# Twelve of sixteen projection tiles inside the last quarter of attention 1, slot rows requested two blocks ahead, and bounds in 64-row tiles

## What was changed

For layer 1, the LoRA product of quarters 0 to 2 and the projection of tiles 0 to 11 are cut into parts of four or five matmuls, placed one every 2.35 units behind the values of the last quarter's units, in banks 6 and 7, with VectorE's residual sums, statistics and copies beside them; ScalarE makes the reciprocal deviation of four tiles at once. Tiles 12 to 15 stay after the attention. The gate weights take the place of a constant that is no longer needed and load earlier, as does the row of the bias. After the attention, odd tiles are copied by VectorE instead of ScalarE. The bounds of layer 0 are applied with 64-row tiles, the added rows being zero. The rows of block j + 2, not j + 1, are requested in block j.

```diff
     nege16 = np.zeros((128, NH, 128), np.float32)
     for h in range(NH):
-        for q in range(4):
-            nege16[32 * q + h, h, :] = -1.0
+        for q in range(2):
+            nege16[64 * q + h, h, :] = -1.0
...
-        T1P = place(88, "T1P", [16, T])
+        T1P = place(124, "T1P", [16, T])
+
+        WG = CSEL
         WS2L = place(134, "WS2L", [16, D])
-        WG = place(94, "WG", [128, NC * (NE + 1)])
-        BPR = place(48, "BPR", [128, D], F32)
+        BPR = place(128, "BPR", [128, D], F32)
...
+                if w == 3 and l == 0:
+                    sp_rows(E)
-
-
-        def sp_rows(E, l):
-            att_last(E, l)
-            if l:
-                E.dma_start(out=BPR[:, :], in_=dram["r_bp1"]).then_inc(ld_bp.sem, ld_bp.tick("r", 16))
-            else:
-                E.dma_start(out=GLN[:, :], in_=dram["r_ln2g"]).then_inc(ld_p0.sem, ld_p0.tick("g", 16))
-                E.dma_start(out=BBA[:, :], in_=dram["r_ln2b"]).then_inc(ld_p0b.sem, ld_p0b.tick("b", 16))
+                if w == 2 and l:
+
+                    E.dma_start(out=BPR[:, :], in_=dram["r_bp1"]).then_inc(ld_bp.sem, ld_bp.tick("r", 16))
+
+
+        def sp_rows(E):
+            att_last(E, 0)
+            E.dma_start(out=GLN[:, :], in_=dram["r_ln2g"]).then_inc(ld_p0.sem, ld_p0.tick("g", 16))
+            E.dma_start(out=BBA[:, :], in_=dram["r_ln2b"]).then_inc(ld_p0b.sem, ld_p0b.tick("b", 16))
 
...
+
+
+        LORA_AT, PART_AT, T1P_AT, HALF_AT, STAT_AT, RQ_AT, NMQ_AT = {}, {}, {}, {}, {}, {}, {}
+        u3_ = UNITS.index((NT - 1, 0, 0))
+        for w_ in range(NT - 1):
+            LORA_AT[u3_ + 2 + 2 * w_] = w_
+            T1P_AT[u3_ + 3 + 2 * w_] = w_
+        for n_ in range(48):
+            i_ = u3_ + 9 + int(n_ * 2.35)
+            t_, p_ = n_ // 4, n_ % 4
+            PART_AT[i_] = (t_, p_)
+            if p_ % 2:
+                HALF_AT[i_ + 1] = (t_, p_ // 2)
+            if p_ == 3:
+                STAT_AT[i_ + 2] = t_
+                if t_ % 4 == 3:
+                    RQ_AT[i_ + 3] = t_ // 4
+                    NMQ_AT[i_ + 4] = t_ // 4
 
...
-                        r = slice(hi * 64, hi * 64 + 32)
+                        r = slice(hi * 64, hi * 64 + 64)
                         h = 2 * pr + hi
...
+                if l and i in LORA_AT:
+                    pe_lora_p(E, LORA_AT[i], 6 + LORA_AT[i] % 2)
+                if l and i in PART_AT:
+                    pe_proj_part(E, *PART_AT[i], 6)
 
...
+                if l and i in RQ_AT:
+                    act_rstd4(E, RQ_AT[i])
 
         def dve_att(E, l):
...
+                if l:
+                    if i in T1P_AT:
+                        dve_t1p(E, T1P_AT[i], 6 + T1P_AT[i] % 2)
+                    if i in PART_AT and PART_AT[i][1] == 0:
+                        dve_scaled1(E, PART_AT[i][0])
+                    if i in HALF_AT:
+                        dve_proj_half(E, *HALF_AT[i], 6)
+                    if i in STAT_AT:
+                        E.wait_ge(pj_e.sem, pj_e.at(1, STAT_AT[i], "x", 1))
+                        dve_stats(E, "p1", STAT_AT[i], XR(STAT_AT[i]))
+                    if i in NMQ_AT:
+                        dve_shift4(E, NMQ_AT[i])
...
-            att_last(E, 1)
-            E.dma_start(out=WG[:, :].rearrange("p (c e) -> p c e", c=NC),
+            E.wait_ge(qn_pe.sem, qn_pe.at(1, NT - 1, NC - 1))
+            E.dma_start(out=WG[:, 0:NC * (NE + 1)].rearrange("p (c e) -> p c e", c=NC),
                         in_=dram["wg"].rearrange("(c p) e -> p c e", p=128)).then_inc(w_gate.sem, w_gate.tick("g", 16))
 
...
+        def pe_lora_p(E, w, b):
+            bank_free(E, b)
+            E.wait_ge(w_lp.sem, w_lp.at("p"))
+            E.wait_ge(at_n.sem, at_n.at(1, w, NC - 1, "o"))
+            for c in range(NC):
+                i = E.matmul(PS[b][0:16, :], GSCRB[:, c * 16:(c + 1) * 16], XBC(c)[:, sl_(w)], start=c == 0, stop=c == NC - 1)
+            i.then_inc(lo_pe.sem, lo_pe.tick(("p", w)))
+            bank[b] = (lo_v, ("p", w))
+
+        def pe_proj_part(E, i, part, b):
+
+            h = part // 2
+            if part == 0:
+                E.wait_ge(w_p.sem, w_p.at(1))
+            if part % 2 == 0:
+                bank_free(E, b + h)
+            for c in range((part % 2) * 4, (part % 2) * 4 + 4):
+                E.matmul(PS[b + h][:, :], XBC(c)[:, i * 128:(i + 1) * 128],
+                         WBP[:, c * D + h * TQ:c * D + (h + 1) * TQ], start=c == 0, stop=False)
+            if part % 2:
+                E.wait_ge(lo_v.sem, lo_v.at("p", i // 4))
+                E.matmul(PS[b + h][:, :], T1P[:, i * 128:(i + 1) * 128], WS2L[:, h * TQ:(h + 1) * TQ],
+                         start=False, stop=True).then_inc(pj_pe.sem, pj_pe.tick((1, i, h)))
+                bank[b + h] = (pj_e, (1, i, "x", h))
+
         def pe_proj1(E):
-            E.wait_ge(at_n.sem, at_n.at(1, NT - 1, NC - 1, "o"))
-            E.wait_ge(w_lp.sem, w_lp.at("p"))
-            for w in range(NT):
-                b = 4 + w % 2
-                bank_free(E, b)
-                for c in range(NC):
-                    i = E.matmul(PS[b][0:16, :], GSCRB[:, c * 16:(c + 1) * 16], XBC(c)[:, sl_(w)], start=c == 0, stop=c == NC - 1)
-                i.then_inc(lo_pe.sem, lo_pe.tick(("p", w)))
-                bank[b] = (lo_a, ("p", w))
-            E.wait_ge(w_p.sem, w_p.at(1))
             E.wait_ge(w_gate.sem, w_gate.at("g"))
-            for i in range(NTT + 4):
-                if i < NTT:
-                    b = (i % 2) * 2
-                    bank_free(E, b)
-                    bank_free(E, b + 1)
-                    if i % 4 == 0:
-                        E.wait_ge(lo_a.sem, lo_a.at("p", i // 4))
-                    for h in range(2):
-                        for c in range(NC):
-                            E.matmul(PS[b + h][:, :], XBC(c)[:, i * 128:(i + 1) * 128],
-                                     WBP[:, c * D + h * TQ:c * D + (h + 1) * TQ], start=c == 0, stop=False)
-                        k = E.matmul(PS[b + h][:, :], T1P[:, i * 128:(i + 1) * 128], WS2L[:, h * TQ:(h + 1) * TQ],
-                                     start=False, stop=True)
-                    k.then_inc(pj_pe.sem, pj_pe.tick((1, i)))
-                    bank[b] = bank[b + 1] = (pj_e, (1, i, "x"))
-                k = i - 2
-                if 0 <= k < NTT:
+            for k in range(NTT + 2):
+                if k == 2:
+                    pe_lora_p(E, 3, 5)
+                for at, i in ((2, 12), (3, 13), (5, 14), (7, 15)):
+                    if k == at:
+                        for part in range(4):
+                            pe_proj_part(E, i, part, (i % 2) * 2)
+                if k < NTT:
                     pe_turn(E, "p1", k, xn(k), 6 + k % 2)
-                k = i - 4
-                if 0 <= k < NTT:
-                    pe_gate(E, k)
-                if i in (NTT + 1, NTT + 2):
-                    pe_hidden_shared(E, ("A", 0, 0), i - NTT - 1, i - NTT)
+                    if k % 2:
+                        bank[7] = (ln_2, ("p1", k))
+                if k >= 2:
+                    pe_gate(E, k - 2)
+                if k in (NTT - 1, NTT):
+                    pe_hidden_shared(E, ("A", 0, 0), k - NTT + 1, k - NTT + 2)
+
+        def rows_of(q, k):
+            return LNM[:, 0:64].rearrange("p (t k) -> p t k", k=4)[:, q * 4:q * 4 + 4, k]
+
+        def act_rstd4(E, q):
+            E.wait_ge(ln_v.sem, ln_v.at("p1", "mv", q * 4 + 3))
+            E.activation(rows_of(q, 2), rows_of(q, 1), AF.Ln, bias=CEPS[:, 0:1]).then_inc(ln_a.sem, ln_a.tick())
+            E.wait_ge(ln_a.sem, ln_a.n)
+            E.activation(rows_of(q, 2), rows_of(q, 2), AF.Exp, scale=-0.5).then_inc(ln_a.sem, ln_a.tick(("p1", "rq", q)))
+
+        def dve_shift4(E, q):
+            E.wait_ge(ln_a.sem, ln_a.at("p1", "rq", q))
+            E.scalar_tensor_tensor(rows_of(q, 3), rows_of(q, 0), -1.0, rows_of(q, 2), ALU.mult, ALU.mult).then_inc(
+                ln_v.sem, ln_v.tick(("p1", "nmq", q)))
 
         def act_proj1(E):
-            for w in range(NT):
-                E.wait_ge(lo_pe.sem, lo_pe.at("p", w))
-                E.activation(T1P[:, sl_(w)], PS[4 + w % 2][0:16, :], AF.Copy, scale=2.0).then_inc(lo_a.sem, lo_a.tick(("p", w)))
-            for i in range(NTT + 3):
-                if i < NTT:
-                    act_rstd(E, "p1", i)
-                k = i - 1
-                if 0 <= k < NTT:
-                    act_norm(E, "p1", k, xn(k), XR(k))
-                k = i - 3
-                if 0 <= k < NTT:
-                    act_take(E, "p1", k, 6 + k % 2)
+            for k in range(NTT + 1):
+
+                if k == 0:
+                    E.wait_ge(at_o.sem, at_o.at(1, len(UNITS) - 1))
+                if k == 4:
+                    E.wait_ge(at_n.sem, at_n.at(1, NT - 1, NC - 1, "o"))
+                if k == 7:
+                    E.wait_ge(pj_pe.sem, pj_pe.at(1, NTT - 1, 1))
+                if k == 8:
```

(82 more changed lines are left out.)

## What the kernel has to compute

```python
# layer 0
x = _layernorm(x + attn0(x))          # attn0 ends in a layer norm; 16 heads of 64
x = _layernorm(x + ffn0(x))
# layer 1
def lora_linear(x, w, b, la, lb):
    return x @ w + b + 2.0 * (x @ la @ lb)
q, k, v = split(lora_linear(x, w_attn, b_attn, la_attn, lb_attn))
k, v = fake_quant(k), fake_quant(v)
out = softmax(causal(q @ k.T / 8)) @ v
x = _layernorm(x + lora_linear(out, w_proj, b_proj, la_proj, lb_proj))
gates = softmax(x @ Wg.T); scores, inds = top_k(gates, 2)
y = sum_k scores_k * expert_inds_k(x)             # silu(x Wgate) * (x Wup), then Wdown
y = y + sigmoid(x @ Wsg.T) * shared(x)
out = _layernorm(x + y)
```

## Baseline

| | us |
|---|---|
| time, median of 3 runs (lowest to highest) | 2997.43 (2966.77 to 3116.11) |
| the profiled execution's own time | 2974.19 |
| its span on the slowest core (all cores 2890.7 to 2972.5) | 2972.5 |
| TensorE matmuls busy | 2510.2 (84%) |
| ScalarE busy | 1400.2 (47%) |
| VectorE busy | 1304.7 (44%) |

### Its profile

The page is one execution under the profiler, slowest core; times in us unless marked ns, Lnnn a source line. Parts: engine busy times, 40 slices in busy tenths (PEclk is TensorE's granted clock), DMA queues, the critical chain, the costliest instruction groups (busy, mean ns, idle before and its releaser), DMA issues.

```text
span 2972.5 us, 43966 instructions; the slowest of 8 cores (2890.7 to 2972.5 us)
## 1 busy us (share of the span) xinstructions
PE 2510.2 (84%) x15108; PEld 1177.8 (40%) x15108; DVE 1304.7 (44%) x1952; ACT 1400.2 (47%) x2076; POOL 225.5 (8%) x226
## 2 busy tenths in 40 slices
PE   4889999995699999979988988685878889687876
PEld 2433333332344444433322322232445666445554
DVE  3547543227685287255475432272212222122238
ACT  4635778992485086055346789544212112112213
POOL 0000000005000000000000000004000000000032
PEclk9988999997899999989989999897989999889988
DMA  7099988904035565554886010203466676657576
GB/s 158 29 162 162 163 144 125 115 3 89 1 60 87 103 107 82 74 120 64 135 127 100 1 30 1 81 1 127 153 222 213 214 237 217 226 178 247 201 252 241
DMA packets 122723, 375.69 MB, mean 126 GB/s; under 512 B 10864, under 2 KB 59760, under 8 KB 109584
## 3 DMA queue, kind: packets, MB, share of 16 engines
q0 software_dynamic: 63488, 236.70, 39.4%
q1 hardware_dynamic: 57696, 134.94, 15.3%
q10 hardware_dynamic: 1328, 1.26, 0.1%
HBM read 412.42 MB, written 136.84 MB: 185 GB/s over the span
## 4 chain that ended last, share of the span: by engine, by line
PE 64%; DMA 13%; DVE 7%; ACT 7%; issue 5%; another core or an unknown queue 1%; POOL 1%; SPq 1%; DVEq 0%; ACTq 0%; POOLq 0%
PE ps L1312 7%; PE ps L1291 7%; PE ps L1781 7%; DMA XSLa<-x_by_slot 6%; PE ps L1001 5%; PE ps L978 5%; PE ps L1932 4%; PE ps L934 4%; ACT PT L1061 4%; PE ps L651 3%; PE ps L1008 3%; PE ps L631 3%; DMA XSLb<-x_by_slot 3%; PE ps L984 3%; PE ps L1821 2%
## 5 line engine op out<-in xcount | busy, mean ns | idle before, releaser
L1056 ACT ACTIVATE PT<-ps,BIASC 128x512 bf16<-128x512 f32 (+3 forms) x640 | 352.1, 622 | 100.6 <-PE ps L988 55.5
L1061 ACT ACTIVATE PT<-ps,BIAP,KVC 128x1024 bf16<-128x1024 f32 (+1 forms) x320 | 321.6, 1087 | 82.6 <-PE ps L988 52.6
L1795 ACT ACTIVATE SG<-ps 128x256 bf16<-128x256 f32 (+1 forms) x188 | 85.8, 456 | 424.8 <-PE ps L1906 227.8
L978 PE MATMUL ps<-QW,ARK 64*128 64x512 bf16 (+3 forms) x1280 | 234.0, 360 | 61.1 <-ACT PT L1061 43.5
L1001 PE MATMUL ps<-PT,ARV 128*64 128x512 bf16 (+3 forms) x1280 | 244.2, 377 | 11.7 <-DVE OC L1148 7.1
L1008 PE MATMUL ps<-PT,CONES 128*64 128x512 bf16 (+3 forms) x1280 | 230.6, 356 | 4.5
L1291 PE MATMUL ps<-XB,WBF 128*128 128x512 bf16 x1024 | 225.0, 383 | 2.7 <-DVE FR L1365 2.7
L1906 PE MATMUL ps<-XTS,WGU 128*128 128x256 bf16 x1984 | 221.6, 273 | 1.2 <-DVE XTS L1893 1.2
L1312 PE MATMUL ps<-WBF,HID 128*128 128x512 bf16 x1024 | 221.3, 379 | 0.0
L1152 DVE RECIPROCAL LC<-LC 128x512 f32<-128x512 f32 x64 | 214.5, 3352 | 6.6
L1906 PEld LDWEIGHTS ps<-XTS,WGU 128*128 128x128 bf16 x1984 | 194.0, 98 | 29.3 <-issue 1.3
(11 more groups left out here) (255 smaller groups left out, 3449.9 us busy)
## 6 DMA issues: line engine op xcount, KB each, us to landing
we_gu_bf<-we_gu POOLq DMA_DIRECT2D x16, 2048.0 KB, 21.4
WBF<-w_ff POOLq DMA_DIRECT2D x32, 1024.0 KB, 9.6
we_d_bf<-we_d POOLq DMA_DIRECT2D x16, 1024.0 KB, 9.2
x_by_slot<-ZERO SPq DMA_DIRECT2D x2, 7936.0 KB, 169.4
SWa<-ws_gu_bf SPq DMA_DIRECT2D x13, 1024.0 KB, 5.2
WBKV<-w_qkv POOLq DMA_DIRECT2D x4, 2048.0 KB, 25.7
ws_gu_bf<-ws_gu POOLq DMA_DIRECT2D x1, 8192.0 KB, 86.3
XSLa<-x_by_slot SPq DMA_DIRECT2D x16, 512.0 KB
```

What stands on the lines that cost most here:

```text
L978: s = E.matmul(PS[b0 + hi][:, f:TQ], ARK[r, pr * T + kt * 128:pr * T + (kt + 1) * 128], qtile(qw, pr)[r, f:TQ], start=True, stop=not is0 a ...
L1056: E.activation(pt(i, hi)[:, f:TQ], PS[b0 + hi][:, f:TQ], AF.Exp, scale=0.125, bias=BIASC[:, k:k + 1]).then_inc(at_e.sem, at_e.tick((l, i)))
L1061: E.activation(both(i)[:, :, f:TQ], PSALL[:, b0 * TQ:(b0 + 2) * TQ].rearrange("p (h q) -> p h q", h=2)[:, :, f:TQ], AF.Exp, scale=KVC[:, 4 ...
```

## Expected

It took TensorE's waits for slot rows to hold up the expert blocks and ScalarE to bound the attention units. Savings of 94 + 35 + 5 = 134 us off 2970, some lost to contention, gave 2845 us, range 2795 to 2920.

## Measured

The edit saved 4.3% of the run time.

| | before | after |
|---|---|---|
| time, median of 4 runs (lowest to highest), us | 3056.77 (2966.77 to 3146.91) | 2850.35 (2845.64 to 2862.58) |
| the profiled execution's own time, us | 2974.19 | 2845.64 |
| its span on the slowest core, us | 2972.5 | 2844.1 |

The ratio of after to before is 0.9565, with a 95% interval of 0.9466 to 0.9663: faster by 4.4%. The median of before contains executions in which the cores of one die ran at a lower clock; the ratio leaves them out, and the two profiled executions compare like with like.

The account below looks back on a forecast made before the run.

Parts of the forecast that it names:

- the largest term: Expert blocks: slot rows requested a block earlier remove TensorE's 106.9 + 22.0 us of waits, 35 given back to down weights, 94 saved.
- the strongest case against the change: Weight gathers fill transfer engines, 129 us return; projection parts stall exponentials by the tail's gain; 2965 us; within 2% given 0.11.
- The wrong step on the bounds: Layer 0 units: 64-row tiles save TensorE at most 0.08 us each, ScalarE's exponentials take 1.22 against 1.20; 5 us saved.
- The tail: Between layer 1's attention and the last transposed tile, 118.6 us shrink to 50 with four tiles left: 68 us saved.
- The wrong step on the attention: Attention 1 with 12 tiles moved in: grows by 28 us, by 33 with VectorE's sums delaying copies; net 35 saved.
- the free 24: Attention 1: ScalarE bounds units at 1.09 us, TensorE needs 0.88, so 0.21 is free, 24 us over 112 units.

## Afterwards

### Why the total came close and its parts were wrong

The forecast was 2845 us out of an undisturbed 2970, by a sum of 134 us of which 9 were written off to contention; the kernel took 2850.35 us (median), 0.9565 of before (0.9466 to 0.9663). The direction was right, and so was the mechanism of the largest term. Three steps failed: that ScalarE sets the pace of layer 0's units (a unit is a pair of heads with a tile of 128 keys), so that 64-row bounds save 5 us (23.8 measured); that the moved projection lengthens attention 1 by 33 us (52.9 measured); and that 35 us of the waits for rows come back as waits for down weights (47 to 62 measured). That their errors nearly cancelled is luck.

**The main cause: slot rows.** The forecast said that TensorE's waits for slot rows (106.9 + 22.0 us on the slowest core) would go, since the rows would be requested a block earlier, and that 35 us would come back as waits for the down weights. That mechanism was right. With this edit alone the expert blocks took 625 us instead of 693 (median of the cores) and the kernel 0.970 of its time; the whole kernel after has 626. The waits for rows, 90 to 129 us by core, fell to zero, and waits for down weights of 47 to 62 us took their place. The forecast of 94 us took the waits of the slowest core; there the blocks gave 86, on the median core 67. Two sizes were off. The waits given back were 56 us on the slowest core, not 35. And about 11 us came from the clock, which was not in the sum: behind the long waits the granted clock had fallen, with a median of 311 ns for a transpose that now takes 219, and over the stage it rose from 0.91 to 0.95.

**Why the down weights wait.** The forecast took only their late request. The other cause is the gather of 2 MB (the gate and up weights of a later block) that is issued 4 to 5 us ahead of them on the same queue. With the order of the two exchanged, the down weights were used 8.0 us after their issue instead of 11.0 in the blocks looked at (medians of a core's waits: 8.5 instead of 10.5), the waits fell from 47-62 to 17-31 us, and the blocks from 626 to 579 us, while the transfers ran at 268 instead of 245 GB/s over the stage. So the stage as a whole was not bound by bandwidth, and the strongest case against the change (full transfer engines, the 129 us come back whole, 2965 us) was not near. Part of it is true all the same: while TensorE waited for the down weights the transfer engines were full, with a share of 0.99 in the median of a core's waits against 0.73 over the stage. The Trainium skill, page "DMA: Bandwidth & Descriptors", section "Two DMAs through the same engine are not ordered", says that within one queue of an engine descriptors start in order; the exchange agrees with it. Some 17 to 31 us of waiting remain; whether the late free buffer explains all of it was not tried.

**The wrong step on the bounds.** The forecast gave the 64-row tiles 5 us, because ScalarE's two exponentials were read as 1.22 us a unit against 1.20 for TensorE. That reading divided a merged row of the timeline (eight exponentials in 4.88 us) by eight, though such a row reaches from the first start to the last end and shows only the pace at which the exponentials came, here TensorE's. TensorE was the bound: with the 64-row bounds alone the unit went from 1.19 to 1.09 us, and attention 0 from 457.5 to 434.7 (433.7 in the whole kernel after). The cost that vanished is a change of tile height: bounds in 32-row tiles started 0.32 us behind the scores in 64-row tiles, bounds in 64-row tiles 0.23, with the same 512 columns. The forecast had this price nearly right (at most 0.08 us a unit) and put it on the wrong engine's account. The Trainium skill, page "TensorEngine Tiling (Array Packing)", section "Key Properties", says that "Changing tiling mode (not just tile) drains the TensorE"; the trace agrees and puts it near 0.1 us.

**The tail, right.** The forecast had 68 us saved behind the attention by leaving four tiles there; 136.7 us became 67.5, so 69.2.

**The wrong step on the attention.** The forecast let attention 1 grow by 33 us: 52 us of matmuls, less 24 us that ScalarE's pace was thought to leave free, plus 5 for VectorE's sums in the way of its copies. It grew by 52.9. Three terms were too small or missing.

First, every part adds a change of the tile's shape, and the LoRA matmul of 16 rows another: four matmuls of 128 rows took 0.97 us to the next scores instead of 0.85, and four with the 16-row matmul 1.29 instead of 1.07, so all the moved matmuls (with the three LoRA products) take about 60 us, not 52. Second, ScalarE waits 6 us, in three places, for VectorE's statistics, a step that the change put between the exponentials; the waits for copies that the forecast had in mind do not show. Third, two of these waits made TensorE stand for 2.5 and 2.2 us, its granted clock then fell to the lower level, and that is worth 5.1 us on every core.

By these numbers I estimate that 60 + 6 + 5 less 53, or about 18 us of the free 24, were used after all; the costs may overlap in part, and no run separates them. Two runs bear on it. With parts of half the size and twice as many, attention 1 took 467.9 us instead of 472.2, although the additional changes of shape cost about 5: the long waits were gone and the clock stayed full. With three of four weight matmuls left out of each part it took 446.9, so 25 us of the 31 left out came back. So the move of the projection alone, with the shorter stretch behind the attention, gave 16.3 us, where 35 were forecast, and the kernel took 0.993 of its time (0.987 to 0.999).

**The sum.** Forecast: 94 + 35 + 5 = 134 us. Measured on the median core: 67 + 16 + 24 = 107; on the slowest cores of the two profiles, which the forecast's 94 had in mind, 86 + 20 + 24, and the spans differ by 128. The total came out close because too cheap an attention and too few waits given back were made up by bounds that gave five times their forecast.

### What to carry to other kernels

A wait that repeats in every block is worth its full length plus the clock that it costs, less what the next transfer in line then shows: look up what else is requested at that moment, and in which order on its queue. The mean share of the transfer engines over a stage (0.73 here) does not tell whether they are full during a wait (0.99). Before work is placed into the free time of another engine's pace, add the changes of tile shape that it brings (here 0.1 us each), and follow each small step that it puts on the pacing engine: one wait of 2.6 us for statistics cost its own length and then some 3 us of TensorE's clock. A row of a timeline that merges several instructions is not a duration; take the repeat distance and the waits, and see which engine waits for which.

### What was not expected of the hardware

Matmuls in tiles of 32 and of 64 rows cost the same for 512 columns, but a step between the two heights costs TensorE about 0.1 us. Padding a short operand with zeros up to its neighbour's height was therefore a gain: 22.8 us over 320 units.

In attention 1 of the kernel after, in stretches where TensorE was otherwise nearly always busy, its granted clock fell to the lower level behind single waits of 2.5 and 2.2 us and stayed there for some 7 and 4 us (pairs of matmuls started 0.54 us apart instead of 0.32).

The time from the ranking to the first expert output differs by die: 80 to 88 us on the cores of one die and 101 to 120 on those of the other. In the profiles of before and of the four experiments that ran on chip 3 it was the die of cores 4 to 7 that took longer, in after and in the two experiments on chip 2 the other. So the side may go with the chip; which chip before and after ran on is not on record. Why is open; it adds some 20 us to one die whatever the kernel.
